# Layer 0 attention: the products with V in two groups of two units a slot, the rest of the slot's TensorE work in another order

**Profiler page.** How to read it: one execution, slowest core, us unless ns; L and a number is a source line. 1 busy time by engine, 2 the same in 40 slices (tenths; PEclk the granted TensorE clock), 3 DMA queues, 4 the chain that set the end, 5 groups by cost and what they waited for, 6 DMA issues and landing times.

```text
span 3054.5 us, 52922 instructions
## 1 busy us (share of the span) xinstructions
PE 2800.0 (92%) x17488; PEld 1433.7 (47%) x17488; DVE 2228.9 (73%) x3234; ACT 1801.6 (59%) x3510; POOL 1339.6 (44%) x1186
## 2 busy tenths in 40 slices
PE   5879999999999999999999976999979989899898
PEld 3523333333333333333333334777747746667567
DVE  5068887888878888878888865888857557466475
ACT  4356566666566665666666634888855445445454
POOL 1067787777877777877778850000010000000000
PEclk9889999999999999999999985999989999999899
DMA  3000000000000000000000001000000000000000
GB/s 87 1 1 1 1 1 1 1 1 1 1 1 1 1 1 1 1 1 1 1 1 1 1 8 55 1 0 0 0 1 1 1 7 0 7 0 0 7 0 7
DMA packets 25276, 15.42 MB, mean 5 GB/s; under 512 B 7821, under 2 KB 23201, under 8 KB 25121
## 3 DMA queue, kind: packets, MB, share of 16 engines
q1 hardware_dynamic: 25120, 13.43, 1.7%
HBM read 11.33 MB, written 2.10 MB: 4 GB/s over the span
## 4 chain that ended last, share of the span: by engine, by line
PE 77%; DVE 15%; issue 5%; ACT 2%; POOL 0%; DVEq 0%; POOLq 0%; ACTq 0%
PE ps L1196 13%; PE ps L1161 8%; PE ps L1426 7%; PE ps L1162 6%; PE ps L1138 4%; PE ps L1184 4%; DVE big L806 4%; PE ps L1358 3%; DVE negm L792 3%; DVE negm L957 2%; PE ps L1367 2%; PE ps L1213 2%; PE ps L1320 2%; PE ps L1322 2%; PE ps L1321 2%
## 5 line engine op out<-in xcount | busy, mean ns | idle before, releaser
L409 POOL TENSOR_TENSOR att_t<-att_t,big 128x512 f32<-128x512 f32 x768 | 983.7, 1281 | 132.2 <-ACT big L539 62.5
L539 ACT ACTIVATE big<-ps 128x512 f32<-128x512 f32 x1024 | 596.6, 596 | 529.8 <-PE ps L1162 523.1
L792 DVE TENSOR_REDUCE negm<-ps 128x16 f32<-128x1024 f32 x512 | 623.2, 1217 | 141.5 <-PE ps L1139 135.1
L806 DVE TENSOR_TENSOR big<-big,ps 128x1024 f32<-128x1024 f32 x512 | 613.7, 1200 | 27.8 <-PE ps L1184 27.0
L1196 PE MATMUL ps<-big 128*64 128x512 f32 x2048 | 556.3, 623 | 0.7 <-ACT big L564 0.7
L1161 PE MATMUL ps<-qhi,kst 128*128 128x512 f16 x1024 | 398.5, 389 | 0.1
L1162 PE MATMUL ps<-q,kst 128*128 128x512 f16 x1024 | 390.6, 381 | 0.0
L654 ACT ACTIVATE big<-ps 128x512 f32<-128x512 f32 (+3 forms) x384 | 168.1, 489 | 250.9 <-PE ps L1397 188.6
L1426 PEld LDWEIGHTS ps<-vbd,big 128*128 128x128 f32 x2304 | 285.3, 193 | 41.6 <-issue 29.0
L436 POOL COPY wq_dup<-wt 128x64 f32 (+1 forms) x32 | 7.6, 236 | 676.8 <-PE ps L1358 676.7
L1426 PE MATMUL ps<-vbd,big 128*128 (+1 forms) x2304 | 295.9, 275 | 0.0
(11 more groups left out here) (211 smaller groups left out, 5077.6 us busy)
## 6 DMA issues: line engine op xcount, KB each, us to landing
x_sb<-in_L_attn_hidden_states SPq DMA_DIRECT2D x4, 512.0 KB, 6.2
big<-in_L_ffn_W SPq DMA_DIRECT2D x8, 256.0 KB
big<-in_L_ffn_w SPq DMA_DIRECT2D x1, 2048.0 KB, 8.3
out_x<-x_sb SPq DMA_DIRECT2D x4, 512.0 KB, 3.2
big<-in_L_attn_Wqkv SPq DMA_DIRECT2D x1, 768.0 KB, 7.6
big<-in_L_attn_w_q SPq DMA_DIRECT2D x1, 512.0 KB, 7.3
big<-in_L_attn_w_o SPq DMA_DIRECT2D x1, 512.0 KB, 5.4
vcur<-in_positions SPq DMA_DIRECT2D x2, 256.0 KB, 3.9
```

Source lines behind the costliest of these rows:

```text
L409: last = nc.gpsimd.tensor_tensor(w, e[:, 0] if u == 1 else w, e[:, u], ALU.add)
L539: nc.scalar.activation(weights_of(h)[:, u, :], ps[:, 2 + u % 2, :], ACT.Exp).then_inc(e_ready, 1)
L792: nc.vector.tensor_reduce(negm[h % 2][:, t, 0:16], s_ps.rearrange("p (u c r) -> p c u r", u=U, c=NCH), mybir.AxisListType.XY, ALU.max, neg ...
L806: nc.vector.tensor_tensor(e, e, ps[:, 5, :].unsqueeze(1).to_broadcast([P, 2, BANK]), ALU.mult).then_inc(p_ready, 1)
```

**Timings so far.**

- median of three runs: 3059.29 us
- profiled execution, its own time: 3056.32 us
- profiled execution, span: 3054.5 us
- TensorE matmul busy: 2800.0 us (92%)
- VectorE busy: 2228.9 us (73%)
- ScalarE busy: 1801.6 us (59%)
- GpSimd busy: 1339.6 us (44%)
- matmul busy from 400 to 1600 us, inside layer 0's attention: 1152.6 of 1200 us, granted clock 1.00

**Task.**

```python
kc = k.reshape(B, NH, C, SPLIT, HD)          # C = 16 chunks of SPLIT = 64 keys
vc = v.reshape(B, NH, C, SPLIT, HD)
scores = jnp.einsum('bhqd,bhckd->bhcqk', q, kc) * scale
w = jax.nn.softmax(scores, axis=-1)          # within each chunk
chunk_out = jnp.einsum('bhcqk,bhckd->bhcqd', w, vc)
sum_w = w.sum(axis=-1, keepdims=True)
combined = (chunk_out * sum_w).sum(axis=2)
total = sum_w.sum(axis=2)
out = combined / (total + 1e-09)
out = out.transpose(0, 2, 1, 3).reshape(B, S, NH * HD)
return out @ w_o.T
```

**Modification.** In TensorE's loop `quarter` is gone: `products(h, i)` computes two units in a row, twice a slot, in place of one unit four times a slot. The first group stands behind score tile 1, the second behind score tile 3. Score tile 0 of the slot three ahead now precedes the query and shared projections, the output projection comes between turned tiles 3 and 4, and turned tile 5 precedes score tile 3. In VectorE's loop the fourth normalization of a slot precedes the inversion.

```diff
@@ VectorE
                 if more:
                     maxima(h + 2, 1)
+                if later:
+                    normalize(h - 2, 3)
                 if late:
                     invert(h - 1)
-                if later:
-                    normalize(h - 2, 3)
                 if more:
                     maxima(h + 2, 2)
@@ TensorE
-            def products(k, u):
-
+            def products(h, i):
+
+                k, first = (h - 3) // 2 if h % 2 else (h - 4) // 2, (0 if h % 2 else 4) + 2 * i
+                if not 0 <= k < SLOTS // 2:
+                    return
                 b, head, g, half = head_of(2 * k)
-                if u == 0:
-                    pe.wait_ge(v_ready, b * NKV + g + 1)
-                    if k:
-                        pe.wait_ge(o_ready, k)
-                pe.wait_ge(p_ready, (2 * k + 1) * 4 + u // 2 + 1)
-                for m in range(2):
-                    last = nc.tensor.matmul(ps[m * D:(m + 1) * D, 4, :], V[:, g, u, :], weights_of(2 * k + m)[:, u, :],
-                                            start=(u == 0), stop=(u == U - 1))
-                last.then_inc(pv_psum, 1)
-
-            def quarter(h, q):
-
-                k, u = (h // 2 - 2, 5 + q) if h % 2 == 0 and q < 3 else (h // 2 - 1, 0 if h % 2 == 0 else 1 + q)
-                if 0 <= k < SLOTS // 2:
-                    products(k, u)
+                for u in range(first, first + 2):
+                    if u == 0:
+                        pe.wait_ge(v_ready, b * NKV + g + 1)
+                        if k:
+                            pe.wait_ge(o_ready, k)
+                    pe.wait_ge(p_ready, (2 * k + 1) * 4 + u // 2 + 1)
+                    for m in range(2):
+                        last = nc.tensor.matmul(ps[m * D:(m + 1) * D, 4, :], V[:, g, u, :], weights_of(2 * k + m)[:, u, :],
+                                                start=(u == 0), stop=(u == U - 1))
+                    last.then_inc(pv_psum, 1)
@@ TensorE's loop
                     turn_maxima(h + 1)
-                quarter(h, 0)
                 if more:
                     scores(h + 2, 1)
+                products(h, 0)
                 if here:
                     turned_scores(h, 1)
-                if h % 2 and pair_left(h) is not None:
-                    project_output(pair_left(h))
-                if here:
                     turned_scores(h, 2)
                 if late:
                     sum_chunks(h - 1)
-                quarter(h, 1)
                 if more:
                     scores(h + 2, 2)
                 if here:
                     turned_scores(h, 3)
+                if h % 2 and pair_left(h) is not None:
+                    project_output(pair_left(h))
+                if here:
                     turned_scores(h, 4)
                 if late:
                     spread_inverse(h - 1)
+                if here:
+                    turned_scores(h, 5)
                 if more:
                     scores(h + 2, 3)
-                if here:
-                    turned_scores(h, 5)
-                quarter(h, 2)
+                products(h, 1)
                 if here:
                     turned_scores(h, 6)
+                if 0 <= h + 3 < SLOTS:
+                    scores(h + 3, 0)
                 if pair_asked(h) is not None:
                     queries(h)
                 if shared_of(h) is not None:
                     project_shared(h)
-                if 0 <= h + 3 < SLOTS:
-                    scores(h + 3, 0)
                 if here:
                     turned_scores(h, 7)
-                quarter(h, 3)
```

**Outcome.** Slower: a run takes 3.6% more time than it did.

The changed kernel takes 3163.82 us (median of four runs, 3162.14 to 3183.99) against 3058.47 us: a ratio of 1.036 over all runs with a 95% interval of 1.0315 to 1.0404; the medians alone give 1.034, since one of the four runs took 3183.99 us. It is slower by 105 us.

A forecast was written before the change was run, and what follows sets the result against it. TensorE was taken to set the time in layer 0's attention, two slots lasting about 26.4 us. About 110 us lost against about 48 won gave about 60 us slower: 3120 us, range 3075 to 3160, slower 0.80.

The forecast's parts named there:

- Grouping saves 38 to 58 us: TensorE, layer 0's attention: two units in a row save one entry and drain per group, 0.3 to 0.45 us a slot.
- Query projections make transposes wait 0.6 us in 62 slots, 37 us: Behind query projections: ScalarE empties the shared bank after 2.25 us, only 1.8 us of TensorE work lies between.
- Key projections cost 65 us, slots without a key or value projection 8 us: Behind key projections: 2.4 us more idle in 27 slots; other slots wait about 0.35 us for tile 0's maxima.
- The sum, 110 us lost: Layer 0's attention: waits behind query and key projections and for tile 0's maxima, together 110 us lost against about 48 won.
- The earlier normalization removes only small waits: VectorE's third normalization (as the forecast numbers it), moved earlier, removes only small waits; no size given.
- The other side: Grouped products save over 0.5 us a slot, 64 us, transposes and score tiles hardly wait: about 3005 us; faster 0.14.

**Why the prediction missed.**

The forecast was 3120 us, 60 us slower, within 3075 to 3160 us: 110 us of new waiting against 48 us that the grouping saves. The kernel came out at 3163.82 us, 105 us slower. The direction was right and the terms that had a price came out close to it; the sum was short of terms, and the top of the range was missed by 4 us.

The main cause of the outcome is the place of the key projections: they now stand just ahead of turned tile 7, the next transpose and score tile 1, with no product unit between, while ScalarE and VectorE empty the bank. With the key and value projections alone moved ahead of the second product group, and ScalarE's copies of them with them, the kernel took 3063.2 us, 101 us less than the change (96 us with the 4 to 6 us taken off by which the kernel before ran faster on the experiments' chips). The gain holds two effects of one idle stretch, told by TensorE's waits and busy time in layer 0's attention: 72 us of waiting, and 26 us in which TensorE was busy longer at a lower clock.

- **Grouping saves 38 to 58 us.** Right. A group of two units took 1.87 us, two single ones 2 x 1.01 us, and a slot has fewer changes between tile shapes. In layer 0's attention TensorE was busy for 1561.58 us before, and for 1513.05 us in the changed kernel with the key and value projections moved, where the granted clock was 1.00. That is 49 us less; the kernel before ran at 0.99, so that a few us of it may be clock. The Trainium skill, "TensorEngine Tiling (Array Packing)", says under Key Properties that changing the tiling mode drains TensorE; the traces agree as far as they go, the pass ahead of a product unit taking 0.31 us in place of 0.22 us.
- **Query projections make transposes wait 0.6 us in 62 slots, 37 us.** Right in size: 0.62 us at one, 37.0 us in 62 waits. In part this was luck: the prediction's own terms, 2.25 us until the bank is empty less 1.8 us of work, give 0.45 us and not 0.6. They leave out that the transpose starts only 0.26 us after ScalarE's copy has ended (1012.49 and 1012.75 us).
- **Key projections cost 65 us, slots without a key or value projection 8 us.** Right. Behind key projections, transposes waited 5.5 us before and 41.0 us after, and score tile 1 25.4 us before and 54.8 us after: 65 us more, 3.4 us a slot in place of 1.1 us. Score tile 1 behind slots without such a projection waits 5.8 us.
- **The sum, 110 us lost.** This is the step that failed: it took the projections for all that would be waited for. Turned tile 4 now waits 0.74 us on average in 64 slots, 47.6 us in all, for ScalarE's exponential 2. A product unit had stood between the chunk sums and score tile 2; it is gone, and ScalarE still has exponential 1 and two casts to do before; with the grouping alone and a group in that place, turned tiles waited 0.8 us. With exponential 2 put ahead of the casts that wait fell to 0.7 us, and the kernel took 3138.0 us, 26 us less than the change (20 us so corrected); the rest came back as waiting for the maxima and lower clock. The other way, 21 us of waiting at score tile 0 of the slot three ahead went away, which the sum did not have either; no run shows by itself why.
- **The clock was put at nothing, without a reason.** Idle stretches of 3.8 us around a transpose left TensorE at a lower granted clock, so that a product group took 3.48 us in place of 1.94 us. With extra matmuls that add zeros in part of the idle time, and every dependency left as it was, the granted clock of layer 0's attention came back from 0.98 to 1.00 and the kernel took 3133.0 us, 31 us less (25 us so corrected). The kernel before lost some time this way too, so what the change added is less, 21 to 27 us by TensorE's busy times.
- **The earlier normalization removes only small waits.** The 8.4 us that the spread inverse waited are gone, but the normalization is not shown to be the reason: with the grouping alone and the normalization in its old place that wait was 0.6 us.

With the sizes measured: 37 us at the query projections, 65 us at the key projections, 6 us behind slots without one and 48 us for the exponentials, less 21 us at score tile 0 and 8 us at the spread inverse, make the 127 us of waiting. TensorE's busy time fell by 22 us (1561.58 to 1539.37 us), which is a saving of 43 to 49 us less 21 to 27 us of added clock loss; only the 22 us are measured as they stand, and the lower ends are estimates from the time at the lower clock level (24 us of the loop before). The added waiting less the busy time gives 105 us, and layer 0's attention takes 103 us longer.

The other side, that grouped products would win because the slower engines run ahead, did not come about, not even with the grouping alone in the order of before: 3073.0 us, 20 us slower than before, with 111 us of waiting for the maxima in place of 49 us.

**What to carry to other kernels.**

In a pipeline where the busiest engine takes its work in order, a piece of work that waits for nobody is also the spacing between a writer and its reader; before such pieces are put together, list for every result that comes back from another engine how much work is left between, and look at all of them, not only at those next to the moved piece. An idle stretch of TensorE can cost twice, by its length and by the slower matmuls behind it. And a wait that is taken away gives back its length only as far as the next wait lets it: taking away 47 us of waiting for the exponentials shortened the kernel by 20 to 26 us.

**What the hardware showed unexpectedly.**

The granted clock answered to idle stretches of a few microseconds inside a stage that is 89% busy. Of two levels, 1.2 and 2.4 GHz, the matmuls behind 1.82 and 2.00 us of idle time around one transpose ran part of the time at the lower one (3.48 us for a group; mean granted clock 0.66 from 998 to 1003 us), those behind 1.11 and 2.00 us in one place (3.63 us from 967.74 us on) but not in another (1.94 us from 1054.96 us on). In the kernel before, 2.13 us of idle time ahead of 1185.93 us was followed by a single unit of 1.97 us in place of 1.08 us. The Trainium skill, "TensorE: Matmul & The Clock Gate", says in Part 1, on the HAM clock gate, that the throttled state is the default and that activity releases it. The traces agree: with 416 more matmul instructions in the idle time the program was 25 to 31 us faster.
